# Expert stages: the second SAGE layer's normalized rows on ScalarE, the residual one VectorE stage sooner, the similarity copies ahead of the exponentials

## The chip, the cores and the metric

One NeuronCore of a Trainium2 chip runs the whole program. The metric is the device time of one execution in microseconds. Before the change it was 1030.85 us, the median of 3 runs (1030.76 to 1032.33).

## The reference, cut to what matters

Four blocks with residuals over 1250 nodes of width 512: two SAGE graph layers, a product-key expert layer (PEER), a GIN graph layer, and an attention layer whose number of key heads a router chooses. The change lies where the second SAGE layer meets the expert layer:

```python
x = x + _L0_gnn_ref(_layernorm(x), edge_index, ...)   # its last step: relu(mean @ Wl1.T + bl1 + h @ Wr1.T)
x = x + _L0_ffn_ref(_layernorm(x)[None], w_q, keys, down, up)[0]

def peer_forward(x, w_q, keys, down, up):             # 8 heads, 2 x 256 keys, top 16
    q = x @ w_q * (1.0 / np.sqrt(1.0 + BN_EPS))
    sim = einsum('pbnhd,hkpd->pbnhk', queries, keys)
    v0, i0 = top_k(sim[0], 16)
    v1, i1 = top_k(sim[1], 16)
    all_scores = v0[..., :, None] + i0[..., None, :]
    scores, pk_indices = top_k(all_scores, 16)
    h = gelu(einsum('bnd,bnhkd->bnhk', q, down[pk_indices]))
    h = h * softmax(scores)
    return einsum('bnhk,bnhkd->bnd', h, up[pk_indices])
```

The layer norm is over 512 columns, (x - mean) / sqrt(var + 1e-5). The row that is meant here is that norm's result for one tile of 125 nodes.

## The kernel before, in words

The 1250 nodes are 10 tiles of 125 rows. The kernel first builds a dense count matrix of the edges and runs the first SAGE layer (to about 168 us), then the expert stages, then the GIN layer, the router and the attention. Everything is written for each engine as a list in program order, with semaphores by hand; there is no planner. An engine runs its list strictly in order, so an instruction that waits holds up all behind it.

The expert stages are a software pipeline of 13 stages. `all_steps` runs `peer_step(t)` for t = 0, 1, 2 written out, 3 to 9 as a hardware loop, 10 to 12 written out. In stage t four tiles are worked on: tile t gets the second SAGE layer, its residual, its norm and the transposed row; tile t-1 gets its query, similarities, hidden values and top-16 searches; tile t-2 gets the search among the pair sums, exponentials, masks, weights and diagonals; tile t-3 gets the expert output, the residual and the next layer's norm. `there(t - n)` leaves out what does not exist at the ends.

VectorE's list in a stage: the eight pick stages of tile t-2 (`pick_stage`, L1418 and L1420), then `TOP_ORDER`, ten pieces of the search of tile t-1 numbered n = 0 to 9 (`top_stage`: L1388 best eight, L1390 their places, L1392 replacing them). Pieces n = 4 and n = 5 are the replacements of the two halves, n = 6 is a best-eight piece. In between stand `mean_T2` (after n = 1, the neighbours' mean for tile t), `inv_sums` (after n = 2, softmax sums and their inverses, which need ScalarE's `chosen_exps`) and `x1_piece`: 0 residual with relu (L1358, waits for TensorE's layer output `s1_dense`), 1 and 2 the statistics (L1363, L1367), all after n = 5, and 3 the normalized row (L1371), after n = 6. GpSimd makes the inverse deviation between them (`inv_std`, an addition and a power of -1/2).

ScalarE's list: query copy (`queries_S`, L927), exponentials of half 0 (`exps`, L949 and L953), copy of transposed SAGE rows (`rows_T`, L919), copy of the similarities of half 0 (`sims`, L933), exponentials of half 1, hidden values (L939), mask of half 0 (L961), similarities of half 1, mask of half 1, `chosen_exps` (L966), `tanh` (L943), copy of the expert output (`up_S`, L985), `diagonals` (L974, waits for the inverse sums), the next layer's norm (`norm_high`, six instructions from L829 to L843 with GpSimd's `norm_scale` in their middle), copy of the transposed row (`front`, L923), weights (L980).

TensorE's list: query matmuls (L1773), SAGE rows, similarities of half 0 (L1826), hidden values, similarities of half 1, the expert output `up` (L1856), the SAGE layer (L1766 twice and a bias, L1640), the neighbour sum of tile t+1 (L1717, not in the last stages), `back_upper` (L1836, waits for the diagonals), the transposes of the row (`front_rows`, L1636, wait for the semaphore `x1_norm`), `back_lower` (L1836). The similarities of half 1 wait until ScalarE has copied half 0, since both use the same PSUM banks. From stage 10 on TensorE fills in with parts of the GIN sums (L1735).

GpSimd's list: `pair_scores` of both halves (L691 to L705; VectorE's first pick of a half waits for its L700), coefficients (L762), GELU's end (L756), in stages 10 and 11 `own_counts` (L679), `shift` (L733), `chosen` half 0 (L713, waits for mask 0), `gelu_tile` (L740, L743, L745; tanh waits for the last), `chosen` half 1, `residual2` (L766, `norm_high` waits for it), `lower_rows` (L723), `gelu_half` (L750), `norm_scale` (L627, L630), `inv_std` for the row (L618, L621), `norm_low` (L635, waits for L843).

Of the kernel before, what the change touches and what calls it, by code (L numbers as in the profile page):

```python
# [18 lines left out]
ALU = mybir.AluOpType  # L19
ACT = mybir.ActivationFunctionType  # L20
# [3 lines left out]
ROWS = 125  # L24
# [26 lines left out]
LN_EPS = 1e-5  # L51
# [6 lines left out]
FREE = 1  # L58
# [11 lines left out]
def build(nc, a, out):  # L70

    ctx = ExitStack()
    with ctx:
# [6 lines left out]
        ds = bass.ds  # L80
# [5 lines left out]
        xs = sb("xs", [128, TILES, D])  # L86
# [14 lines left out]
        row = sb("row", [128, D])  # L101
# [364 lines left out]
        def there(t):  # L466
            return not isinstance(t, int) or 0 <= t < TILES
# [122 lines left out]
        def _(g):  # L590
# [23 lines left out]
            def inv_std(n, dve_sem, dve_at, sem_out, b):  # L614
# [6 lines left out]
                nc.gpsimd.tensor_tensor(rstd[0:ROWS, b:b + 1], rstd[0:ROWS, b:b + 1], nhalf[0:ROWS, 0:1], ALU.pow  # L621
                                        ).then_inc(sem_out, 1)

            def norm_scale(t, act_sem, pool_sem):
                g.wait_ge(act_sem, 6 * t + 3)
                g.nop(nofuse=True)
                nc.gpsimd.tensor_scalar(ln_s[0:ROWS, 3:4], ln_s[0:ROWS, 2:3], 1.0 / D, LN_EPS, ALU.mult, ALU.add  # L627
                                        ).then_inc(pool_sem, 1)
                g.wait_ge(pool_sem, 2 * t + 1)
                nc.gpsimd.tensor_tensor(ln_s[0:ROWS, 3:4], ln_s[0:ROWS, 3:4], nhalf[0:ROWS, 0:1], ALU.pow  # L630
                                        ).then_inc(pool_sem, 1)
# [137 lines left out]
            def peer_step(t):  # L769
                if there(t - 2):  # L770
                    pair_scores(t - 2, 0)
                    pair_scores(t - 2, 1)
                if there(t - 3):
                    coefficients(t - 3)
                if there(t - 2):
                    gelu_end(t - 2)
                    if isinstance(t, int) and t == TILES:
                        own_counts(own_h, 0)
                    elif isinstance(t, int) and t == TILES + 1:
                        own_counts(own_l, 1)  # L780
                    shift(t - 2)
                    chosen(t - 2, 0)
                if there(t - 1):
                    gelu_tile(t - 1)
                if there(t - 2):
                    chosen(t - 2, 1)
                if there(t - 3):
                    residual2(t - 3)
                if there(t - 2):
                    lower_rows(t - 2, 0)  # L790
                    lower_rows(t - 2, 1)
                if there(t - 1):
                    gelu_half(t - 1)
                if there(t - 3):
                    norm_scale(t - 3, ln3_act, ln3_pool)
                if there(t):
                    inv_std(2 * t, x1_dve, 3 * t + 3, x1_rstd, 0)
                if there(t - 3):
                    norm_low(t - 3, xA, ln3_act, ln3_done)

# [18 lines left out]
        def _(act):  # L819
# [96 lines left out]
            def rows_T(t):  # L916
                act.wait_ge(s1_tr, t + 1)
                act.wait_ge(f_q, t + FREE)
                nc.scalar.copy(colB[:, :, :], psTr).then_inc(s1_trT, 1)  # L919

            def front(t):
                act.wait_ge(f_tr, t + 1 + FREE)
                nc.scalar.copy(colB[:, :, :], psTr).then_inc(f_trT, 1)  # L923
# [63 lines left out]
            def peer_step(t):  # L987
                if there(t - 1):
                    queries_S(t - 1)
                if there(t - 2):  # L990
                    exps(t - 2, 0)
                if there(t):
                    rows_T(t)
                if there(t - 1):
                    sims(t - 1, 0)
                if there(t - 2):
                    exps(t - 2, 1)
                if there(t - 1):
                    hidden(t - 1)
                if there(t - 2):  # L1000
                    mask(t - 2, 0)
                if there(t - 1):
                    sims(t - 1, 1)
                if there(t - 2):
                    mask(t - 2, 1)
                    chosen_exps(t - 2)
                if there(t - 1):
                    tanh(t - 1)
                if there(t - 3):
                    up_S(t - 3)  # L1010
                if there(t - 2):
                    diagonals(t - 2)
                if there(t - 3):
                    norm_high(t - 3, xs, xA, ln3_act, ln3_pool, ln3_done)
                if there(t):
                    front(t)
                if there(t - 2):
                    weights_S(t - 2)
# [119 lines left out]
        def _(v):  # L1138
# [214 lines left out]
            def x1_piece(t, piece):  # L1353

                if piece == 0:
                    v.wait_ge(s1_dense, t + 1 + FREE)
                    v.wait_ge(x_again, 16 * t + 16)
                    nc.vector.scalar_tensor_tensor(xs[0:ROWS, ds(t, 1), :], psOut.unsqueeze(1), 0.0,  # L1358
                                                   xres[0:ROWS, :].unsqueeze(1), ALU.max, ALU.add).then_inc(x1_dve, 1)
                elif piece == 1:  # L1360
                    v.wait_ge(x1_dve, 3 * t + 1)
                    v.nop(nofuse=True)
                    nc.vector.bn_stats(st[0:ROWS, 0, :], xs[0:ROWS, ds(t, 1), :]).then_inc(x1_dve, 1)  # L1363
                elif piece == 2:
                    v.wait_ge(x1_dve, 3 * t + 2)
                    v.nop(nofuse=True)
                    nc.vector.bn_aggr(mv[0:ROWS, 0, :], st[0:ROWS, 0, :]).then_inc(x1_dve, 1)  # L1367
                else:
                    v.wait_ge(x1_rstd, 2 * t + 2)
                    v.wait_ge(f_tr, t + FREE)  # L1370
                    nc.vector.tensor_scalar(row[0:ROWS, :].unsqueeze(1), xs[0:ROWS, ds(t, 1), :], mv[0:ROWS, 0, 0:1],  # L1371
                                            rstd[0:ROWS, 0:1], ALU.subtract, ALU.mult).then_inc(x1_norm, 1)

            def top_stage(t, s, k):

# [54 lines left out]
            def peer_step(t):  # L1430

                if there(t - 2):
                    for s_, k in PICK_ORDER:
                        pick_stage(t - 2, s_, k)
                for n, (s_, k) in enumerate(TOP_ORDER):
                    if there(t - 1):
                        top_stage(t - 1, s_, k)
                        if n == 8:
                            top_index(t - 1, 0)
                        elif n == 9:  # L1440
                            top_index(t - 1, 1)
                    if there(t) and n == 1:
                        mean_T2(t)
                    if there(t - 2) and n == 2:
                        inv_sums(t - 2)
                    if there(t) and n == 5:
                        x1_piece(t, 0)
                        x1_piece(t, 1)
                        x1_piece(t, 2)
                    if there(t) and n == 6:  # L1450
                        x1_piece(t, 3)

            all_steps(v, peer_step)
            v.wait_ge(x2_done, TILES + FREE)
# [693 lines left out]
```

## Time and profile before

| | |
|---|---|
| median of 3 runs | 1030.85 us |
| the profiled execution | 1030.69 us |
| its span, first to last instruction | 1027.9 us |
| mean granted TensorE clock | 0.989 |
| busy: TensorE, VectorE, ScalarE, GpSimd | 969.1, 666.0, 451.8, 213.2 us |
| stages 3 to 9 (loop) | 242.03 to 430.94 us |
| stages 10 and 11 begin | 430.94 and 455.51 us |

The page gives busy time for each engine and, in forty slices, when each was busy; a slice is 25.7 us. Busy shares over the whole span mix stages with different limits, so a change in one stage is read from the timeline of that stage. In a timeline a row gives the start and the length of an instruction, and behind it in brackets how long its engine had been idle and what released it; a row without brackets followed at once. An instruction's length overlaps the next one's by about 0.1 us on ScalarE and VectorE, so that what it costs its engine is the distance between two starts.

### The profile page before, as it was taken

What the parts mean: (1) busy time and instruction counts of PE and PEld (TensorE: products, weight loads), DVE (VectorE), ACT (ScalarE), POOL (GpSimd) and SP (SyncE); (2) the same over time, 40 slices, a digit from 0 to 9 for tenths busy, and PEclk for the clock granted to TensorE, in tenths of its full rate; (3) what the DMA queues carried; (4) which work ended last, traced back from release to release, by engine and by line L of the source; (5) the groups of instructions that cost most, each with busy time, mean ns of one, the idle gap of its engine ahead of it and who ended that gap; (6) DMA issues with size and microseconds to landing.
All of it is one profiled execution on the core that took longest, in us unless ns stands there. A gap on an engine that the chain in (4) does not pass through costs nothing.

```text
span 1027.9 us, 21560 instructions
## 1 busy us (share of the span) xinstructions
PE 969.1 (94%) x7340; PEld 701.4 (68%) x7340; DVE 666.0 (65%) x1954; ACT 451.8 (44%) x1034; POOL 213.2 (21%) x357
## 2 busy tenths in 40 slices
PE   4999998989999999897999899999999999999997
PEld 2555566657777777587777545547888878888875
DVE  6999662499999999990132354306676666766663
ACT  6535311144555555464211333315555555555552
POOL 3211000155666666774000000000000000000000
PEclk9999999999999999899999899999999999999999
DMA  5600100000000000220000053200000000000000
GB/s 139 173 2 1 52 12 1 12 12 12 11 10 10 10 10 11 82 79 3 1 1 3 0 156 67 50 1 1 2 10 10 10 10 0 10 10 10 10 0 21
DMA packets 23405, 26.29 MB, mean 26 GB/s; under 512 B 7752, under 2 KB 14152, under 8 KB 23346
## 3 DMA queue, kind: packets, MB, share of 16 engines
q1 hardware_dynamic: 23345, 25.48, 8.9%
q8 instruction: 40, 0.66, 0.3%
q14 instruction: 20, 0.16, 0.1%
HBM read 19.06 MB, written 2.56 MB: 21 GB/s over the span
## 4 chain that ended last, share of the span: by engine, by line
PE 67%; DVE 22%; issue 5%; ACT 3%; DMA 1%; DVEq 1%; POOL 1%; SPq 0%; ACTq 0%; POOLq 0%
PE ps L1766 11%; PE ps L2090 10%; PE ps L2073 8%; PE ps L1998 7%; DVE i L1390 6%; PE ps L2048 5%; PE ps L1773 5%; PE ps L2049 4%; PE ps L1786 4%; DVE v L1388 4%; DVE work L1420 4%; PE ps L1662 3%; PE ps L1673 3%; DVE z L1418 3%; DVE work L1392 3%
## 5 line engine op out<-in xcount | busy, mean ns | idle before, releaser
L1092 ACT ACTIVATE adj<-ps,nmax 125x226 f32<-125x226 f32 (+3 forms) x160 | 123.6, 778 | 103.7 <-DVE nmax L1555 89.7
L1555 DVE TENSOR_REDUCE nmax<-ps 125x1 f32<-125x1250 f32 x80 | 115.7, 1446 | 32.0 <-PE ps L2049 31.0
L2073 PEld LDWEIGHTS ps<-ident,adj 125*125 125x125 f32 x800 | 118.4, 187 | 17.7 <-issue 0.8
L2073 PE MATMUL ps<-ident,adj 125*125 125x125 f32 x800 | 128.1, 274 | 0.7 <-DVE wC L1571 0.3
L813 POOL COPY adj<-rinv 125x512 f32<-125x512 f32 x10 | 6.1, 613 | 426.8 <-DVE rinv L1593 426.8
L1766 PE MATMUL ps<-wD,colB 128*125 128x512 f32 x200 | 91.2, 599 | 1.7 <-DVE colB L1588 0.9
L2048 PE MATMUL ps<-adj,regA 128*125 128x512 f16 (+2 forms) x240 | 84.8, 353 | 1.3 <-ACT adj L1092 1.2
L2049 PE MATMUL ps<-adj,regA 128*125 128x512 f16 (+2 forms) x240 | 81.0, 338 | 0.0
L1766 PEld LDWEIGHTS ps<-wD,colB 128*125 128x125 f32 x200 | 36.1, 187 | 44.7 <-issue 44.7
L1390 DVE FIND_INDEX8 i<-v,work 125x8 uint32<-125x256 f32 x160 | 64.0, 419 | 0.0
L1388 DVE MAX8 v<-work 125x8 f32<-125x256 f32 x160 | 55.2, 411 | 11.3 <-ACT work L933 11.3
L1459 DVE TENSOR_TENSOR xs<-xs,ps 125x512 f32 (+1 forms) x10 | 6.9, 688 | 76.3 <-PE ps L1640 76.3
L2090 PE MATMUL ps<-wA,work 125*64 125x125 f32 x400 | 51.5, 275 | 0.0
L2090 PE MATMUL ps<-wB,work 125*64 125x125 f32 x400 | 51.5, 275 | 0.0
L2090 PE MATMUL ps<-regB,work 125*64 125x125 f32 x400 | 51.4, 275 | 0.0
L2090 PE MATMUL ps<-wC,work 125*64 125x125 f32 x400 | 51.4, 275 | 0.0
L1717 PEld LDWEIGHTS ps<-adj,regB 125*128 125x128 f16 x800 | 46.7, 99 | 6.4 <-DVE regB L1327 2.7
L1735 PEld LDWEIGHTS ps<-adj,regA 125*128 125x128 f16 x800 | 45.0, 97 | 7.2 <-issue 5.1
L1717 PE MATMUL ps<-adj,regB 125*128 (+1 forms) x800 | 47.5, 222 | 2.2 <-DVE regB L1327 2.2
L1735 PE MATMUL ps<-adj,regA 125*128 125x125 f16 x800 | 45.9, 218 | 3.9 <-issue 2.4
L2090 PEld LDWEIGHTS ps<-wC,work 125*64 125x64 f32 x400 | 42.1, 136 | 4.7 <-issue 0.2
L2090 PEld LDWEIGHTS ps<-wA,work 125*64 125x64 f32 x400 | 42.0, 136 | 4.7
(267 smaller groups left out, 2109.9 us busy)
## 6 DMA issues: line engine op xcount, KB each, us to landing
xres<-in_x SPq DMA_DIRECT2D x10, 250.0 KB
out_x<-adj SPq DMA_DIRECT2D x10, 250.0 KB
adj<-adj SPq DMA_DIRECT2D x8, 208.5 KB, 4.0
regA<-in_x SPq DMA_DIRECT2D x1, 1500.0 KB
wA<-in_Wl0T SPq DMA_DIRECT2D x1, 1024.0 KB, 13.5
wB<-in_Wr0T SPq DMA_DIRECT2D x1, 1024.0 KB, 19.0
wC<-in_Wl1T SPq DMA_DIRECT2D x1, 1024.0 KB, 16.5
wD<-in_Wr1T SPq DMA_DIRECT2D x1, 1024.0 KB, 18.6
```

Of the source, the lines that this page charges most:

```text
L1092: nc.scalar.activation(probs[h % 2][:, lo:hi], psScore(h % 2)[:, lo:hi], ACT.Exp, bias=nmax[0:ROWS, h:h + 1], accum_out=psum_p[0:ROWS, i, ...
L1388: last = nc.vector.max(best, keys)
L1390: last = nc.vector.max_index(i16[0:ROWS, h, eight], best, keys)
L1555: nc.vector.tensor_reduce(nmax[0:ROWS, h:h + 1], psScore(h % 2), X, ALU.max, negate=True).then_inc(a_max, 1)
L1717: return mm(psAgg[:, f, :], x[0:ROWS, k, i, 128 * f:128 * f + 128], counts(k)[0:ROWS, at], start=start, stop=stop)
L1735: return mm(psSum[t][:, f, :], xA[0:ROWS, k, i, 128 * f:128 * f + 128], counts(k)[0:ROWS, t * ROWS:(t + 1) * ROWS], start=start, stop=stop)
L1766: last = mm(o, lhs[:, f, :], w[:, f, :], start=start and f == 0, stop=stop and f == FC - 1)
L1998: return mm(o, w[:, f, 128 * c:128 * c + 128], x4T[:, f, at], start=f == 0, stop=f == FC - 1)
L2048: mm(o, q, key_h[:, h, lo:hi], start=True, stop=False)
L2049: last = mm(o, q, key_l[:, h, lo:hi], start=False, stop=True)
L2073: last = tr(psTP[bank][:, ROWS * (k - lo):ROWS * (k - lo + 1)], probs[h % 2][:, ROWS * k:ROWS * (k + 1)], idr)
L2090: last = mm(psPV[DHEAD * i:DHEAD * (i + 1), c, :], vals[:, k, DHEAD * h:DHEAD * (h + 1)], probT[h % 4][:, k, :], start=k == 0, stop=k == T ...
```

## The change

On VectorE the three first pieces of `x1_piece` stand after n = 4 instead of n = 5, the fourth is gone, and the second statistics instruction waits also for `x1_norm` of the tile before. On GpSimd `x1_scale` takes the place of `inv_std` in the stage: it makes the inverse deviation and also the negated mean times it, four instructions instead of two. On ScalarE `x1_row` makes the row in one activation with both as scale and bias, behind `norm_high` and ahead of `front`. Also on ScalarE the order of the first part of a stage is new: queries, SAGE rows, similarities 0, exponentials 0, similarities 1, exponentials 1, hidden values, masks 0 and 1.

```diff
--- before.py
+++ after.py
@@ -621,6 +621,17 @@
                 nc.gpsimd.tensor_tensor(rstd[0:ROWS, b:b + 1], rstd[0:ROWS, b:b + 1], nhalf[0:ROWS, 0:1], ALU.pow
                                         ).then_inc(sem_out, 1)
 
+            def x1_scale(t):
+
+                g.wait_ge(x1_dve, 3 * t + 3)
+                g.nop(nofuse=True)
+                nc.gpsimd.tensor_scalar(rstd[0:ROWS, 0:1], mv[0:ROWS, 0, 1:2], LN_EPS, None, ALU.add).then_inc(x1_rstd, 1)
+                nc.gpsimd.tensor_scalar(mv[0:ROWS, 1, 0:1], mv[0:ROWS, 0, 0:1], -1.0, None, ALU.mult).then_inc(x1_rstd, 1)
+                g.wait_ge(x1_rstd, 4 * t + 1)
+                nc.gpsimd.tensor_tensor(rstd[0:ROWS, 0:1], rstd[0:ROWS, 0:1], nhalf[0:ROWS, 0:1], ALU.pow).then_inc(x1_rstd, 1)
+                g.wait_ge(x1_rstd, 4 * t + 3)
+                nc.gpsimd.tensor_tensor(rstd[0:ROWS, 1:2], mv[0:ROWS, 1, 0:1], rstd[0:ROWS, 0:1], ALU.mult).then_inc(x1_rstd, 1)
+
             def norm_scale(t, act_sem, pool_sem):
                 g.wait_ge(act_sem, 6 * t + 3)
                 g.nop(nofuse=True)
@@ -794,7 +805,7 @@
                 if there(t - 3):
                     norm_scale(t - 3, ln3_act, ln3_pool)
                 if there(t):
-                    inv_std(2 * t, x1_dve, 3 * t + 3, x1_rstd, 0)
+                    x1_scale(t)
                 if there(t - 3):
                     norm_low(t - 3, xA, ln3_act, ln3_done)
 
@@ -918,6 +929,13 @@
                 act.wait_ge(f_q, t + FREE)
                 nc.scalar.copy(colB[:, :, :], psTr).then_inc(s1_trT, 1)
 
+            def x1_row(t):
+                act.wait_ge(x1_rstd, 4 * t + 4)
+                act.wait_ge(f_tr, t + FREE)
+                act.nop(nofuse=True)
+                nc.scalar.activation(row[0:ROWS, :].unsqueeze(1), xs[0:ROWS, ds(t, 1), :], ACT.Identity,
+                                     bias=rstd[0:ROWS, 1:2], scale=rstd[0:ROWS, 0:1]).then_inc(x1_norm, 1)
+
             def front(t):
                 act.wait_ge(f_tr, t + 1 + FREE)
                 nc.scalar.copy(colB[:, :, :], psTr).then_inc(f_trT, 1)
@@ -987,21 +1005,20 @@
             def peer_step(t):
                 if there(t - 1):
                     queries_S(t - 1)
-                if there(t - 2):
-                    exps(t - 2, 0)
                 if there(t):
                     rows_T(t)
                 if there(t - 1):
                     sims(t - 1, 0)
+                if there(t - 2):
+                    exps(t - 2, 0)
+                if there(t - 1):
+                    sims(t - 1, 1)
                 if there(t - 2):
                     exps(t - 2, 1)
                 if there(t - 1):
                     hidden(t - 1)
                 if there(t - 2):
                     mask(t - 2, 0)
-                if there(t - 1):
-                    sims(t - 1, 1)
-                if there(t - 2):
                     mask(t - 2, 1)
                     chosen_exps(t - 2)
                 if there(t - 1):
@@ -1013,6 +1030,7 @@
                 if there(t - 3):
                     norm_high(t - 3, xs, xA, ln3_act, ln3_pool, ln3_done)
                 if there(t):
+                    x1_row(t)
                     front(t)
                 if there(t - 2):
                     weights_S(t - 2)
@@ -1361,15 +1379,11 @@
                     v.wait_ge(x1_dve, 3 * t + 1)
                     v.nop(nofuse=True)
                     nc.vector.bn_stats(st[0:ROWS, 0, :], xs[0:ROWS, ds(t, 1), :]).then_inc(x1_dve, 1)
-                elif piece == 2:
+                else:
                     v.wait_ge(x1_dve, 3 * t + 2)
+                    v.wait_ge(x1_norm, t + FREE)
                     v.nop(nofuse=True)
                     nc.vector.bn_aggr(mv[0:ROWS, 0, :], st[0:ROWS, 0, :]).then_inc(x1_dve, 1)
-                else:
-                    v.wait_ge(x1_rstd, 2 * t + 2)
-                    v.wait_ge(f_tr, t + FREE)
-                    nc.vector.tensor_scalar(row[0:ROWS, :].unsqueeze(1), xs[0:ROWS, ds(t, 1), :], mv[0:ROWS, 0, 0:1],
-                                            rstd[0:ROWS, 0:1], ALU.subtract, ALU.mult).then_inc(x1_norm, 1)
 
             def top_stage(t, s, k):
 
@@ -1443,12 +1457,10 @@
                         mean_T2(t)
                     if there(t - 2) and n == 2:
                         inv_sums(t - 2)
-                    if there(t) and n == 5:
+                    if there(t) and n == 4:
                         x1_piece(t, 0)
                         x1_piece(t, 1)
                         x1_piece(t, 2)
-                    if there(t) and n == 6:
-                        x1_piece(t, 3)
 
             all_steps(v, peer_step)
             v.wait_ge(x2_done, TILES + FREE)
```

## Rows read from the trace of the kernel before

**Rows 1.** The chain of waits, 330 to 360 us: shares by engine and line

```profile
by line: DVE i L1390 20.1%; DVE v L1388 17.8%; DVE work L1420 16.8%; issue 15.5%; DVE z L1418 10.7%; DVE work L1392 8.9%; DVE st L1363 2.4%; DVE xs L1358 2.0%; DVE colA L1344 1.9%; POOL i16f L691 0.8%; DVE zsum L1425 0.7%; DVEq L1344 0.5%; 
```

**Rows 2.** Busy time by stretch: us, each engine (instructions), TensorE's granted clock, DMA share, GB/s

```profile
242.03:269.07 27.04, 26.32 (x205) 19.02 (x205) 25.94 (x121) 15.36 (x38) 17.21 (x29) 1.00 0.04 11
...
425.90:427.00 1.10, 1.06 (x5) 1.06 (x6) 1.10 (x6) 0.00 (x0) 1.00 (x1) 0.50 0.83 322
```

**Rows 3.** Timeline, VectorE, one stage: start, us, line, operation, out<-in, count [idle before<-releaser]

```profile
338.04 0.07 DVE L1392 MATCH_VALUE_LOAD work<-v,work 125x8 f32 x1
...
341.18 0.68 DVE L1358 SCALAR_TENSOR_TENSOR xs<-ps,xres 125x512 f32 x1
...
344.26 0.53 DVE L1371 TENSOR_SCALAR row<-xs,mv,rstd 125x512 f32 x1
344.71 0.08 DVE L1390 MATCH_VALUE_LOAD i<-v,work 125x8 f32 x1
...
350.19 0.91 DVE L1418 MAX8 z<-work 125x8 f32<-125x136 f32 x4 [0.47 <-POOL i16f L691]
```

**Rows 4.** Timeline, TensorE, the same stage

```profile
338.06 0.38 PE L1640 MATMUL ps<-biases,ones_b 65*125 65x512 bf16 x1
...
344.84 0.65 PE L1636 MATMUL ps<-ident,row 125*128 125x125 f32 x4
...
351.61 1.13 PE L1826 MATMUL ps<-wB,colA 64*125 64x512 f32 x4 [0.32 <-ACT colA L927]
```

**Rows 5.** Timeline, GpSimd, end of stage 10

```profile
452.07 1.16 POOL L635 TENSOR_TENSOR regA<-norm_x,regA 125x512 f16<-125x512 f32 x1 [2.36 <-ACT regA L843]
...
453.79 0.24 POOL L694 TENSOR_TENSOR work<-v,work 125x32 f32<-125x32 f32 x1 [0.37 <-DVE work L1398]
...
454.23 1.05 POOL L700 TENSOR_TENSOR work<-v,i16f 125x512 f32<-125x512 f32 x1
```

**Rows 6.** Timeline, ScalarE, one stage and the start of the next

```profile
333.93 0.41 ACT L943 ACTIVATE gt<-gt 128x250 f32<-128x250 f32 x1 [1.63 <-POOL gt L745]
...
336.60 2.43 ACT L974 ACTIVATE diag<-ident,rz 125x125 f32<-125x125 f32 x8 [1.78 <-DVE rz L1428]
...
342.67 0.72 ACT L841 ACTIVATE norm_x<-norm_x,ln_s 125x512 f32<-125x512 f32 x1
343.52 0.62 ACT L843 CAST regA<-norm_x 125x512 f32 x1
...
350.89 0.59 ACT L927 ACTIVATE colA<-ps 128x500 f32<-128x500 f32 x1 [3.21 <-PE ps L1773]
...
354.16 1.00 ACT L933 COPY work<-ps 125x1024 f32<-125x1024 f32 x1
...
356.84 0.75 ACT L961 ACTIVATE work<-work,nhalf 125x544 f32<-125x544 f32 x1
```

**Rows 7.** Timeline, TensorE, end of stage 9 and stage 10

```profile
425.94 1.09 PE L1636 MATMUL ps<-ident,row 125*128 125x125 f32 x4 [3.70 <-DVE row L1371]
...
438.41 1.13 PE L1826 MATMUL ps<-wB,colA 64*125 64x512 f32 x4
```

**Rows 8.** Timeline, ScalarE, stage 10

```profile
434.73 0.59 ACT L927 ACTIVATE colA<-ps 128x500 f32<-128x500 f32 x1 [3.88 <-PE ps L1773]
...
444.54 2.43 ACT L974 ACTIVATE diag<-ident,rz 125x125 f32<-125x125 f32 x8 [0.29 <-DVE rz L1428]
...
451.38 0.62 ACT L843 CAST regA<-norm_x 125x512 f16<-125x512 f32 x1
```

**Rows 9.** Timeline, GpSimd, one steady stage

```profile
357.67 1.34 POOL L713 TENSOR_TENSOR work<-work 125x544 f32<-125x544 f32 x1 [0.16 <-ACT work L961]
```

**Rows 10.** Timeline, ScalarE, start of stage 3

```profile
242.95 0.59 ACT L927 ACTIVATE colA<-ps 128x500 f32<-128x500 f32 x1 [3.21 <-PE ps L1773]
```

**Rows 11.** Timeline, VectorE, stage 10 and start of stage 11

```profile
441.02 1.41 DVE L1388 MAX8 v<-work 125x8 f32<-125x256 f32 x4 [0.71 <-ACT work L933]
...
455.51 0.91 DVE L1418 MAX8 z<-work 125x8 f32<-125x136 f32 x4
```

## The prediction

> **What bounds the kernel now.** The page's slices show TensorE near full everywhere but VectorE at 9 in slices 9 to 18, the expert stages. The chain of waits says who is late there: over one steady stage it runs through VectorE's top-16 searches and little else, ScalarE and TensorE absent [rows 1]. The stage table agrees: 27.04 us a stage, VectorE busy 25.94, ScalarE 15.36, GpSimd 17.21 [rows 2]. TensorE is as busy (26.32) but has short waits in every stage. VectorE's timeline shows its only idle, 0.47 us, where the loop turns over [rows 3]. I count a stage from there: 323.15, 350.19 and so on, seven loop stages (3 to 9), ahead of them stages 0 to 2, behind them 10 to 12. Outside these stages nothing is edited, and I let it keep its length.
>
> **VectorE's part.** The row goes away: from 344.26 to 344.71 is 0.45 us [rows 3]. The added wait ahead of the second statistics instruction is for a row of a stage earlier, long done; it costs its issue, 0 to 0.1, I take 0.03. So 0.42 a stage in stages 1 to 9, where nothing else holds VectorE: at most 3.8 us. The residual moves ahead of four of the eight replacements, which take 3.14 us from 338.04 to 341.18 [rows 3], so VectorE asks for the layer's output 1.6 us sooner. TensorE ended it at 338.44 [rows 4] (bias, 338.06 + 0.38), 2.7 us ahead of the old asking; 1.1 us of cover is left.
>
> **GpSimd's part.** Two one-column instructions more. The nearest row, 32 columns, is 0.24 us [rows 5]; four of that size are 1 us, four of its 512-column kind (1.05) are 4.2. The statistics end some 18.3 us into the stage, ScalarE comes to the row at about 22 (below), so both prices but the very highest are covered. I take 0.
>
> **ScalarE's part, where the weight lies.** The row now stands behind the third layer norm's six instructions and ahead of TensorE's transposes, and the order in front is new: copy of the first similarities, exponentials 0, copy of the second, exponentials 1, hidden, mask 0. GpSimd's first `chosen` waits for mask 0, the GELU polynomial queues behind it, tanh waits for that, and behind tanh on ScalarE come the up copy, the diagonals, the layer norm, the row. Before, this line had slack: the diagonals waited for VectorE's sums and the row was VectorE's. Now it closes into a ring: row, transposes, queries, similarities, mask, tanh, diagonals, norm, next row. I add it up from q, the start of the query copy (350.89 [rows 6]):
> - q to the copy of the second similarities, free of the first copy's delay: the last-stage rows give 438.41 - 434.73 = 3.68 to the matmuls [rows 7, 8], 0.08 more in the loop (351.61 - 350.89 = 0.72 to the first matmuls, there 0.64), and 1.13 + 0.05 until they are done: 4.94 [rows 4, 6].
> - copy, exponentials, hidden, to mask 0: 354.16 to 356.84 is this very sequence, 2.68 [rows 6].
> - mask 0 to `chosen`: 0.83; `chosen` to tanh: 330.63 (357.67 less 27.04) to 333.93, 3.30 [rows 6, 9].
> - tanh and up copy: 0.41 plus about 0.57, less the overlap of neighbours: estimate 0.82.
> - diagonals to the norm's last instruction, with GpSimd's answer between: 336.60 to 343.52, 6.92; that instruction 0.62 less 0.09 overlap, 0.53 [rows 6].
> - the row: an activation of 512 columns takes 0.62 with no column operand and 0.72 with one [rows 6]; it has two. Bounds 0.72 and 0.94, I take 0.83, one more step of the same size. To TensorE 0.08.
>
> Sum 20.93. Transposes, back half and queries, next loop turn: 344.84 to 350.89, 6.05 [rows 4, 6]. The ring is 26.98 us. VectorE alone would now need 26.62. So the ring sets the pace and 0.36 of the 0.42 saved a stage is given back: VectorE runs ahead for some three stages, then meets the layer's output late (the 1.1 us of cover) and waits there, which costs nothing more.
>
> The Trainium skill (ScalarE: Activation LUTs, What ACT_TABLE_LOAD costs) prices each per-partition pointer operand at about 93 ns, which makes the row 0.80; by that figure the ring is 0.03 shorter, 0.2 us in all.
>
> **Start.** In stage 2 TensorE is held by VectorE's mean and goes on into the transposes later than the row is ready, so only stage 1's 0.42 counts: the first ring's q is 242.95 - 0.42 = 242.53 [rows 10]. In stage 0 the longer row lies beside TensorE's sum.
>
> **Loop.** Six rings and 20.93: 242.53 + 161.88 + 20.93 = 425.34 for the last transposes, old 425.94 [rows 7]: 0.60 sooner.
>
> **Stage 10.** The transposes of stage 9 follow an idle of 3.70 us, and the granted clock there is 0.50, the 1.2 GHz level [rows 2, 7]; from them to the queries took 434.73 - 425.94 = 8.79 instead of 6.05 [rows 7, 8]. The idle stays (about 4.0), so I keep 8.79: q = 434.13. Before, only 0.71 us of VectorE's time hung on the copies here [rows 11]. Now, in this order: 4.86 + 2.68 + 0.83 + 3.30 + 0.82 = 12.49 to the diagonals, 6.84 to the norm's last instruction [rows 8], 0.69 to GpSimd's `norm_low` (451.38 to 452.07), 1.40 to its next work (453.79 less 452.07 and less the 0.37 idle, plus a wait's 0.05), 0.44 to the pair scores, 1.05 for these, 0.08 to VectorE [rows 5, 8]. That is q + 22.99 = 457.12 for stage 11's first pick, old 455.51 [rows 11]. There the norm had half a microsecond of cover (0.37 idle and 0.2 behind the pair scores); the diagonals that stood at 444.54 now stand at 446.62, and the 2.1 us eat it. VectorE idles instead, nearly 2 us. From the pick on, order and lengths are the old ones: +1.6 us at the end.
>
> The profiled execution took 1030.69 (span 1027.9 and 2.8 around it), 0.16 below the median. 1030.69 + 1.61 = 1032.3, the forecast: +0.15%. A measurement of this kernel can tell about 0.2% (2.06 us) from no change, so this is formally no change, near the edge of slower.
>
> **Rivals.**
> 1. Offloading simply pays: VectorE stays the bound to the end, 9 x 0.42 = 3.8 less: 1026.9. For it: VectorE has 25.94 of 27.04 busy, ScalarE 15.36 [rows 2]. Against it: the ring, where every wait is on a row, and stage 10, where the old cover is half a microsecond. In a sentence beside: the Trainium skill (Perfetto Trace Analysis, Optimizing Scalar/DVE Operations) says that offloading to ScalarE may make sense where VectorE is saturated; by it the gain would be this one. The saturation agrees with the trace, the free ScalarE only by its busy sum. 10%.
> 2. The ring is shorter than I add up (0.82 and 0.83 are estimates, waits may overlap), VectorE keeps the pace through the loop, stage 10 still turns bad. Then the last transposes come 3.4 sooner, and stage 10 takes 22.99 - 20.78 = 2.2 more from q: -1.2, 1029.5. 18%.
> 3. The other side, one mechanism: the low clock of stage 9 lasts longer. TensorE now idles before the back half too, waiting for later diagonals. If all from the transposes to the queries runs at 1.2 GHz, 5.9 us become 11.7, 2.9 more than 8.79: +4.5, 1035.2. It decides from 0.5 us more than 8.79 on. For it: the idle is longer by 0.3 and has a second gap ahead. Against: in the old run the clock was already down when the transposes began. 17%.
> Forecast: 55%, with its own spread of about 1.2 us (six rings at 0.1 each and 0.5 for stage 10), so some 1031.1 to 1033.5. A third of it lies over 1032.9.
>
> **Numbers.** Faster by over 0.2%: rival 1 and a little of rival 2, 0.12. Slower by over 0.2%: rival 3 and a third of the forecast, 0.35. Within: 0.53. Range 1029.0 to 1035.0: leaves out rival 1 and the far part of rival 3.
>
> **What would show it.** Right: no VectorE row; ring of 27.0 us between query copies; VectorE idle ahead of the residual late in the loop, with TensorE named; diagonals released by ScalarE's own queue and not by the sums; in stage 10 the diagonals near 446.6, `norm_low` near 454, and VectorE idle 2 us ahead of its first pick of stage 11. Wrong: stages of 26.6 us with only the loop's 0.47 idle; that pick before 455; a query copy of stage 10 later than 436 with the clock at 0.50 all the way.

## The result and the profile after

The changed kernel takes 1033.29 us, median of 17 runs (1030.95 to 1036.38); the kernel before, run beside it, 1031.17 (1029.42 to 1032.33). The ratio is 1.0022, with a 95% interval of 1.0015 to 1.0028: slower by 2.3 us, where +1.5 was forecast. The time lies inside the range, but just over the 0.2% that I had called no change, with the interval on both sides of that bound. The profiled execution took 1033.84 us, its span is 1032.1.

From the page of the changed kernel, busy time by engine and the chain's shares:

```profile
PE 971.1 (94%) x7340; PEld 703.8 (68%) x7340; DVE 662.9 (64%) x1944; ACT 460.6 (45%) x1044; POOL 215.0 (21%) x377
...
PE 69%; DVE 17%; issue 6%; ACT 5%; POOL 2%; DMA 1%; DVEq 1%; SPq 0%; ACTq 0%; POOLq 0%
```

The chain over the whole span gained ScalarE (3% before, 5% now) and lost VectorE (22% before, 17% now): the work moved, and so did part of the wait. VectorE's steady stage answers [rows 2, 3]. Stretches of the changed kernel, columns as in [rows 2]:

```profile
228.00:230.00 2.00, 2.00 (x4) 0.79 (x3) 1.97 (x11) 0.53 (x2) 2.00 (x3) 0.54 0.00 0
...
323.57:350.38 26.81, 25.79 (x203) 18.79 (x202) 25.64 (x121) 16.21 (x39) 17.08 (x29) 1.00 0.03 9
...
490.00:500.00 10.00, 8.54 (x91) 8.41 (x92) 0.00 (x0) 2.19 (x6) 0.00 (x0) 0.83 0.02 3
```

A stage is 0.2 us shorter than the 27.04 of before, and VectorE is busy for 25.64 of it. The other two lines show where the clock is down: at 228 to 230 us (0.54) and at 490 to 500 us (0.83). Before, both stretches had 1.00.

The ring can be read off ScalarE. Its timeline in the changed kernel, over one turn:

```profile
337.62 0.41 ACT L961 ACTIVATE gt<-gt 128x250 f32<-128x250 f32 x1 [2.55 <-POOL gt L756]
...
338.40 2.43 ACT L992 ACTIVATE diag<-ident,rz 125x125 f32<-125x125 f32 x8
...
345.32 0.62 ACT L854 CAST regA<-norm_x 125x512 f32 x1
345.85 0.81 ACT L936 ACTIVATE row<-xs,rstd 125x512 f32 x1
...
352.76 0.59 ACT L945 ACTIVATE colA<-ps 128x500 f32<-128x500 f32 x1 [3.21 <-PE ps L1785]
...
357.69 1.01 ACT L951 COPY work<-ps 125x1024 f32<-125x1024 f32 x1 [0.42 <-PE ps L1838]
...
360.38 1.39 ACT L979 ACTIVATE work<-work,nhalf 125x544 f32<-125x544 f32 x2
```

The diagonals (L992) stand right behind tanh and the up copy, with no idle: VectorE's sums no longer release them, as they did in [rows 6]. The row (L936) takes 0.81 us behind the norm. By the Trainium skill's figures (ScalarE: Activation LUTs, What ACT_TABLE_LOAD costs) the estimate for two pointer operands is 0.80; the trace agrees.

Stage 10. TensorE's timeline of the changed kernel, answering [rows 7]:

```profile
427.33 1.10 PE L1648 MATMUL ps<-ident,row 125*128 125x125 f32 x4 [3.77 <-ACT row L936]
```

ScalarE's, answering [rows 8]:

```profile
436.05 0.59 ACT L945 ACTIVATE colA<-ps 128x500 f32<-128x500 f32 x1 [3.80 <-PE ps L1785]
...
448.44 2.43 ACT L992 ACTIVATE diag<-ident,rz 125x125 f32<-125x125 f32 x8
...
455.28 0.62 ACT L854 CAST regA<-norm_x 125x512 f16<-125x512 f32 x1
```

and VectorE's, answering [rows 11]:

```profile
442.04 1.49 DVE L1402 MAX8 v<-work 125x8 f32<-125x256 f32 x4 [1.63 <-ACT work L951]
...
459.04 0.91 DVE L1432 MAX8 z<-work 125x8 f32<-125x136 f32 x4 [2.25 <-POOL work L711]
```

VectorE waits 2.25 us for GpSimd's pair scores, where it waited for nothing measurable before. The first pick of stage 11 stands 22.99 us behind the query copy, as the prediction summed it.

**Where the time is.** The stage section begins 0.73 us later in this profile (169.28 against 168.55), which no edit explains; between kernels of this study that start varies from 168.3 to 171.2. So places below are counted from it.

| place | before | after | difference |
|---|---|---|---|
| query copy of stage 3 | 74.40 | 75.86 | +1.46 |
| query copy of stage 9 | 236.41 | 237.28 | +0.87 |
| transposes of stage 9 | 257.39 | 258.05 | +0.66 |
| query copy of stage 10 | 266.18 | 266.77 | +0.59 |
| first pick of stage 11 | 286.96 | 289.76 | +2.80 |
| first matmul behind the stages | 320.34 | 323.90 | +3.56 |
| from there to the span's end | 539.0 | 538.9 | -0.1 |

The loop gives back 0.59 of a loss at the start, the last two stages lose again. With the 0.73 this is the 4.2 between the spans; the medians are only 2.1 apart, since one profiled execution is one draw from a spread of several us.

### The profile page after: what moved, and what is told of

It reads as the page before. It is cut to its first block, busy times and chain, and to the rows that moved or that the text cites. A ratio compares the mean times of both kernels' runs of the same rounds, so it can differ in the third digit from the quotient of the medians.

```text
span 1032.1 us, 21594 instructions
## 1 busy us (share of the span) xinstructions
PE 971.1 (94%) x7340; PEld 703.8 (68%) x7340; DVE 662.9 (64%) x1944; ACT 460.6 (45%) x1044; POOL 215.0 (21%) x377
## 4 chain that ended last, share of the span: by engine, by line
PE 69%; DVE 17%; issue 6%; ACT 5%; POOL 2%; DMA 1%; DVEq 1%; SPq 0%; ACTq 0%; POOLq 0%
PE ps L1778 11%; PE ps L2102 9%; PE ps L2085 8%; PE ps L2010 7%; PE ps L1785 5%; PE ps L2060 5%; PE ps L2061 4%; PE ps L1798 4%; DVE i L1404 3%; PE ps L1674 3%; DVE v L1402 3%; DVE work L1434 3%; PE ps L1685 3%; DVE z L1432 2%; PE ps L1747 2%
## 5 line engine op out<-in xcount | busy, mean ns | idle before, releaser
L1848 PE MATMUL ps<-diag,work 125*128 125x125 f32 x320 | 40.9, 284 | 5.5 <-issue 5.5
```

## The loss at the start

TensorE's timeline around the layer's second half of stage 2; before:

```profile
220.40 1.13 PE L1826 MATMUL ps<-wB,colA 64*125 64x512 f32 x4 [0.97 <-ACT work L933]
221.45 3.70 PE L1766 MATMUL ps<-wD,colB 128*125 128x512 f32 x8
226.75 3.70 PE L1766 MATMUL ps<-wC,colA 128*125 128x512 f32 x8 [1.60 <-DVE colA L1344]
```

and after:

```profile
219.33 1.13 PE L1838 MATMUL ps<-wB,colA 64*125 64x512 f32 x4
220.39 3.70 PE L1778 MATMUL ps<-wD,colB 128*125 128x512 f32 x8
227.40 5.39 PE L1778 MATMUL ps<-wC,colA 128*125 128x512 f32 x8 [3.31 <-DVE colA L1362]
```

The earlier copy of the first similarities takes away TensorE's wait of 0.97 us. TensorE runs ahead and idles 3.31 us in one piece ahead of `wC`, since VectorE's mean comes when it came. Then the same eight matmuls take 5.39 instead of 3.70: the granted clock is 0.54 in that stretch (above), most of it at 1.2 GHz. A wait removed from an engine with slack became an idle that cost 1.7 us of real time, and the ring has nowhere to absorb it. It is no chance of one execution: the profiles of experiments 1 and 7, which have the new order too, show 5.39 us behind idles of 2.63 and 3.11.

## The experiments

Each was timed in five rounds beside the kernel before; ratios are against that. Places are counted from the start of the stage section.

**1. The order alone.** The kernel before with ScalarE's new order; row and residual stay.

```
 queries_S(t - 1)
-exps(t - 2, 0)
 rows_T(t)
 sims(t - 1, 0)
+exps(t - 2, 0)
+sims(t - 1, 1)
 exps(t - 2, 1)
 hidden(t - 1)
 mask(t - 2, 0)
-sims(t - 1, 1)
 mask(t - 2, 1)
```

> The kernel before with ScalarE's new order alone; the row stays on VectorE. Theory A (the order is what costs: mask 0, tanh, the diagonals and the norm come later): VectorE keeps its 27.04 us a stage, since the row does not hang on ScalarE, but in stage 10 the chain from the query copy to the first pick of stage 11 is 22.99 instead of 20.78, and TensorE's longer idle in stage 2 may let its clock fall as in the changed kernel: 2 to 4 us slower than before. Rival B (the order is harmless, it is the row on ScalarE that costs): within 0.5 us of before.

1033.59 us, ratio 1.0022 (1.0013 to 1.0030). TensorE at the place of the loss, and VectorE's first pick of stage 11:

```profile
227.60 5.39 PE L1765 MATMUL ps<-wC,colA 128*125 128x512 f32 x8 [2.63 <-DVE colA L1343]
...
457.33 0.91 DVE L1417 MAX8 z<-work 125x8 f32<-125x136 f32 x4 [1.63 <-POOL work L700]
```

The order alone costs what the whole change costs, with the same 5.39 us and the same kind of wait ahead of stage 11. In the loop the two differ: here the queries start 1.54 late in stage 3, 0.73 in stage 4 and 0.1 from stage 5 on, because VectorE, still 27.03 us a stage, sets the pace and the rest has slack. In the changed kernel the loss stays. Of the cost, the first matmul behind the stages has 1.1 us in this profile; the rest lies behind it, where the clock differs between profiles (experiment 5).

**2. The row alone.** The changed kernel with ScalarE's old order (experiment 1's diff, reversed).

> The changed kernel with ScalarE's old order: row on ScalarE, residual one stage sooner. Theory A: the ring through ScalarE is about 1.7 us shorter than VectorE's stage and does not bind; VectorE sets 26.8 us a stage (0.23 less than before, as the changed kernel's trace shows), stage 10 as before: 1.5 to 2.2 us faster than before. Rival B (ScalarE is too late with the row in any order): stages of 26.9 or more and a late stage 10, 1 us or more slower than before.

1028.41 us, ratio 0.9973 (0.9962 to 0.9985): 2.8 us faster. Stages of 26.80, `wC` 3.70 us long behind 1.43 of idle, no new wait ahead of stage 11, queries of stage 9 1.4 us sooner than before. So moving the row pays, and the order costs 2.3 us without it and 5 with it (1.0022 against 0.9973).

**3. The residual sooner, alone.** The kernel before with the residual and both statistics instructions one place ahead.

```
-if there(t) and n == 5:
+if there(t) and n == 4:
     x1_piece(t, 0)
```

> The kernel before with the residual and the statistics after the fifth piece of the search instead of the sixth, row still on VectorE after the seventh. Theory A: nothing is shorter or later, within 0.5 us of before. Rival: VectorE meets the layer's output too early and waits, 0.3 us or more a stage, 3 us slower.

1031.49 us, ratio 1.0000 (0.9992 to 1.0009); the query copies of all loop stages stand within 0.01 us of those of before. This part is free and, alone, useless.

This profile shows one thing more. TensorE's work in stages 9 and 10 is that of the kernel before, behind the same idle of 3.70 us, and still the query copy of stage 10 comes 1.22 us sooner: from the transposes of stage 9 it took 7.57 us at a mean clock of 0.79, before 8.79 at 0.67. So for how long the clock stays down there differs from profile to profile. Of the ten profiles with no filler at that place, six have 7.5 to 7.7 us (experiments 1, 2, 3, 7, 10 and 11) and four 8.6 to 8.9 (before, changed, 6 and 9).

**4. The idles filled, too much.** The changed kernel with unread matmuls of 512 columns on TensorE, six ahead of `wC` in stage 2 and eight ahead of the transposes of stage 9; their results go nowhere. TensorE's own loop ends with stage 8 and its stage 9 is written out, so that the test on t holds there.

```
+def keep_warm(n):
+    for _ in range(n):
+        mm(psUp, wA[:, 0, 0:ROWS], wA[:, 0, :], start=True, stop=True)
 to_rows(psOut, colB, wD, stop=False)
+if isinstance(t, int) and t == 2:
+    keep_warm(6)
...
+if isinstance(t, int) and t == TILES - 1:
+    pe.wait_ge(b_upS, t - 3 + 1 + FREE)
+    keep_warm(8)
```

> The changed kernel plus matmuls whose result nobody reads, into an expert-output bank that is free there: 6 of 512 columns in stage 2 ahead of the layer's second half, where TensorE idled 3.31 us, and 8 in stage 9 ahead of the transposes, where it idled 3.77. Theory (the fallen clock costs: 1.8 us in stage 2, 2.7 us between the transposes of stage 9 and the query copy of stage 10): the granted clock stays at 1.00 in both places, the query copy of stage 3 comes 1.5 to 1.9 us sooner, the pick of stage 11 another 2.2 sooner: 3 to 4 us faster than the changed kernel, 1 to 2 us faster than before. Rival (the ring and the late stage 10 are the whole loss, the clock falls anyway or elsewhere): as slow as the changed kernel, 2 us over before.

1033.32 us, ratio 1.0025 (1.0015 to 1.0035): no gain. TensorE's timeline:

```profile
223.57 5.31 PE L1819 MATMUL ps<-wA 128*125 128x512 f32 x12
228.72 3.60 PE L1778 MATMUL ps<-wC,colA 128*125 128x512 f32 x8
...
422.93 7.03 PE L1819 MATMUL ps<-wA 128*125 128x512 f32 x16
```

Each runs as two passes of 0.43 us, so six fill 5.3 us and overrun an idle of 3.3. The clock was kept (`wC` 3.60), and the overrun ate the gain; the eight in stage 9 ran 7.03 us in an idle of 3.77. The size was wrong; experiment 5 mends it.

**5. The same, sized to the idles:** three and four.

> As e4, with the unread matmuls cut to what the idles hold: e4's trace shows that each takes 0.86 us (two passes of 0.43), so 6 and 8 ran 5.2 and 6.9 us, past the idles of 3.31 and 3.77. Now 3 (2.6 us) in stage 2 and 4 (3.4 us) in stage 9. Theory: the clock stays at 1.00 in both places and nothing is late by them; the query copy of stage 3 comes 1.8 us sooner than in the changed kernel, that of stage 10 another 2.7, VectorE's 2.25 us of idle ahead of stage 11 goes: 3 to 4 us faster than the changed kernel, 1 to 2 us faster than before. Rival (the clock is not worth this, the ring alone is the loss): within 0.5 us of the changed kernel.

1032.72 us, ratio 1.0010 (1.0000 to 1.0021). Against the changed kernel the query copy of stage 3 is 1.70 us sooner, that of stage 10 4.43, the first pick of stage 11 4.46. Six loop stages stay at 26.90. So the start's loss is the idle's, with the low clock behind it, and the ring hands it on undiminished. But the first matmul behind the stages is only 2.57 sooner, and the time by 0.6 (medians) to 1.2 us (ratios), with intervals that overlap. Some 2 us more are lost behind the stages. Stretches from the first matmul there to one and the same VectorE instruction some 120 us on (a subtraction, L1537 before), in the kernel before, in this one and in experiment 11:

```profile
488.89:609.80 120.91, 114.20 (x800) 84.74 (x801) 39.67 (x80) 29.48 (x77) 7.79 (x20) 0.96 0.09 27
...
490.11:612.95 122.84, 116.61 (x802) 86.39 (x801) 39.68 (x81) 29.49 (x77) 7.85 (x20) 0.94 0.09 27
...
489.36:615.49 126.13, 118.48 (x800) 88.16 (x801) 39.68 (x81) 29.54 (x77) 7.88 (x20) 0.92 0.09 26
```

The other engines are busy for the same time to 0.1 us; the stretch is longer where the clock (0.96, 0.94, 0.92) is lower. In all thirteen profiles of this study its length times its clock is 115.1 to 115.9 us, and from its end to the span's end it is 418.0 to 418.1. So what takes gain back here is the clock, in this one stretch. What lowers it there was not found.

**6. A filler for VectorE.** Experiment 2 with two pieces of the search exchanged, so that (4,0) no longer follows the value search (3,0) on whose result it waits.

```
-TOP_ORDER = [(0, 0), (0, 1), (1, 0), (1, 1), (2, 0), (2, 1), (3, 0), (4, 0), (3, 1), (4, 1)]
+TOP_ORDER = [(0, 0), (0, 1), (1, 0), (1, 1), (2, 0), (3, 0), (2, 1), (4, 0), (3, 1), (4, 1)]
```

> e2 (row on ScalarE, old order there) with VectorE's pieces (2,1) and (3,0) exchanged, so that (4,0) no longer follows the piece whose result it reads. Theory (without the row between them, (4,0) waits 0.2 us for (3,0)): the stage falls from 26.8 to 26.6 us, 1.4 to 1.8 us faster than e2, 4 to 4.5 us faster than before. Rival (the pause is the end of any four best-eights, or ScalarE's row becomes the bound): within 0.4 us of e2.

1028.38 us, ratio 0.9968 (0.9957 to 0.9979). Stages of 26.60 instead of 26.80, as expected, so 1.2 us over six. But 1.4 to 1.8 us were expected against experiment 2, and the time shows 0.5, with intervals that overlap. In the profiles 0.9 goes in stage 10: from transposes to queries it took 8.61 us at the low clock, in experiment 2 7.67, the two lengths that experiment 3 describes.

**7. The same exchange in the changed kernel.**

> The changed kernel with the same exchange of (2,1) and (3,0). Theory (the ring through ScalarE sets 26.9 us a stage whatever VectorE needs): query copies still 26.90 us apart, VectorE now waits somewhere in each stage, time within 0.5 us of the changed kernel. Rival (VectorE is the bound there too, at 26.85): 1.5 us faster than the changed kernel.

1033.54 us, ratio 1.0023 (1.0013 to 1.0032), query copies 26.92 apart. VectorE's timeline, ahead of the residual:

```profile
366.44 0.69 DVE L1376 SCALAR_TENSOR_TENSOR xs<-ps,xres 125x512 f32 x1 [0.23 <-PE ps L1652]
```

VectorE's work is 0.2 shorter and the stage is not: it waits 0.23 for the layer's output instead. This is the plainest sign of the ring: its length is 26.9 us, whatever VectorE needs.

**8. Experiment 2 with four unread matmuls in stage 9.**

> e2 with 4 unread matmuls in stage 9 only. Theory: the query copy of stage 10 comes 2.7 us sooner, but with the old order only VectorE's idle behind the similarity copies (0.71 us in the kernel before) hangs on it: 0.3 to 1 us faster than e2. Rival (the low clock costs 2.7 us in any order): 2 us or more faster than e2.

1030.45 us, ratio 0.9995 (0.9986 to 1.0004): 2 us slower than experiment 2, against expectation. The query copy of stage 10 came 1.64 us sooner, but the first pick of stage 11 only 0.08: in that order VectorE did not wait for it. Behind the stages the stretch of experiment 5 took 126.16 us at a clock of 0.92, in experiment 2 121.66 at 0.95. But this profile is that of the slowest of eleven executions (1033.77 us), so how much of it the median has is not known, and the 2 us stay unexplained.

**9. Experiment 2 with the residual in its old place** (experiment 3's diff, reversed).

> e2 with the residual and the statistics back behind the sixth piece: only the row moves to ScalarE. Theory (VectorE sets the stage, the earlier residual only gives the row a margin): the row's scale and bias are ready 1.6 us later, the transposes about 0.4 us later in a stage, still ahead of what VectorE needs: stages of 26.8, within 0.5 us of e2. Rival (the earlier residual is what makes e2 fast): a stage of 27.0 or more, 2 us slower than e2.

1030.31 us, ratio 0.9988 (0.9979 to 0.9997), 1.5 us slower than experiment 2, where at most 0.5 was expected. The intervals just overlap. The loop is the same (26.80). In the profile the loss is made in stage 1, where this edit makes the row late. TensorE's timeline there in experiment 2, and in this kernel:

```profile
209.49 0.65 PE L1649 MATMUL ps<-ident,row 125*128 125x125 f32 x4 [0.40 <-ACT row L936]
210.80 3.84 PE L1786 MATMUL ps<-colB,wA 128*128 128x125 f32 x32 [0.67 <-ACT colB L941]
```

```profile
209.75 0.65 PE L1649 MATMUL ps<-ident,row 125*128 125x125 f32 x4 [1.98 <-ACT row L936]
211.06 5.46 PE L1786 MATMUL ps<-colB,wA 128*128 128x125 f32 x32 [0.67 <-ACT colB L941]
```

TensorE idles 1.98 us instead of 0.40, and the query matmuls behind take 5.46 instead of 3.84; the granted clock is 0.66 from 210 to 215 us, in experiment 2 1.00. From the query copy of stage 1 to that of stage 3 it is 51.25 us, in experiment 2 49.87, so 1.38 more. Experiment 10, whose aggregate is late too, shows the same 5.46 behind an idle of 1.47. (The 8.87 us from the transposes of stage 9 to the queries, against 7.67, are the two lengths of experiment 3.) The residual one place sooner, of no use alone, pays at the start once the row is on ScalarE.

**10. Experiment 6 with the aggregate behind the next search.** 

```
     x1_piece(t, 1)
+if there(t) and n == 5:
     x1_piece(t, 2)
```

> e6 with the second statistics instruction behind the following best-eight piece, so that it no longer waits for the first one's result. Theory: 0.1 us less a stage, 26.5, the row 1.3 us later but still in time: 0.5 to 1 us faster than e6, 3.5 to 4.5 faster than before. Rival (the transposes now come too late and the second similarities hold VectorE): stages of 26.6 or more, as slow as e6 or slower.

1025.05 us (1024.19 to 1026.71), ratio 0.9941 (0.9928 to 0.9955): 6.1 us faster than the kernel before, the best of all. VectorE's timeline in experiment 6, and in this kernel:

```profile
338.45 0.69 DVE L1382 BATCH_NORM_STATS2 st<-xs 125x6 f32 x1
339.28 0.18 DVE L1387 BATCH_NORM_AGGREGATE mv<-st 125x2 f32<-125x6 f32 x1
339.45 1.41 DVE L1403 MAX8 v<-work 125x8 f32<-125x256 f32 x4
340.78 0.07 DVE L1407 MATCH_VALUE_LOAD work<-v,work 125x8 f32 x1
```

```profile
336.12 0.69 DVE L1382 BATCH_NORM_STATS2 st<-xs 125x6 f32 x1
336.73 1.39 DVE L1403 MAX8 v<-work 125x8 f32<-125x256 f32 x4
338.04 0.16 DVE L1387 BATCH_NORM_AGGREGATE mv<-st 125x2 f32<-125x6 f32 x1
338.12 0.06 DVE L1407 MATCH_VALUE_LOAD work<-v,work 125x8 f32 x1
```

From the statistics to the replacement's value load it was 2.33 us and is 2.00. The aggregate waited for the instruction just ahead of it (0.83 from start to start, against 0.61 for the search that waits for nothing) and now costs 0.08 instead of 0.17. I had expected 0.1 a stage and 0.5 to 1 us in all; it is 0.35, stages of 26.25, and the ratio gained 0.0027, 2.8 us, with intervals that do not overlap. In the profiles the queries of stage 9 come 1.9 us sooner than in experiment 6 and its transposes 2.3; 0.9 more lies behind them at the low clock (7.67 us against 8.61), which this edit does not explain.

**11. The changed kernel with three unread matmuls in stage 2 alone.**

> The changed kernel with 3 unread matmuls in stage 2 alone. Theory (the ring hands a delay at its start on to the end): query copy of stage 3 sooner by 1.7 us as in e5, still 1.7 sooner in stages 9 and 10, first pick of stage 11 sooner by 1.7: 1 to 1.8 us faster than the changed kernel, 0.5 to 1 us slower than before. Rival (a later place gives the 1.7 us back): within 0.5 us of the changed kernel.

1033.26 us, ratio 1.0016 (1.0006 to 1.0027). TensorE's timeline:

```profile
223.54 2.74 PE L1819 MATMUL ps<-wA 128*125 128x512 f32 x6
227.03 3.70 PE L1778 MATMUL ps<-wC,colA 128*125 128x512 f32 x8 [0.75 <-DVE colA L1362]
```

`wC` takes 3.70 again; queries of stage 3 1.69 us sooner, of stage 9 1.67, of stage 10 2.75, the pick of stage 11 2.76. The ratio gained 0.0006, 0.6 us, and the intervals overlap. Of the 2.75 in stage 10, 1.09 is the other length at the low clock (7.63 us against 8.72), though nothing there differs from the changed kernel. The idle in stage 2 therefore explains the late start, but its removal doesn't bring its price back in the total: behind the stages this profile, of the second slowest of twelve executions (1035.32 us), has the 126.13 us shown in experiment 5.

## Why the prediction came out as it did

The ring, the late wait in the loop and the new wait ahead of stage 11 came as said. Two terms missed, one agreement is luck, and the total stands 1 us over the forecast.

- **The ring.** Predicted 26.98 us between query copies, measured 26.90. Its pieces: query to second similarities 4.93 (4.94), to mask 0 2.69 (2.68), mask to `chosen` 0.83 (0.83), `chosen` to tanh 3.31 (3.30), tanh to diagonals 0.78 (0.82), norm 6.92 (6.92), row 0.81 (0.83), transposes to queries 6.05 (6.05). That the waits of the steady loop add up like this is shown by experiment 7. Rival 2, the shorter ring, falls.
- **VectorE's saving: the step "So 0.42 a stage" failed.** Experiment 2, where VectorE sets the pace, has stages of 26.80: 0.24 saved. The row of 0.45 us had stood between the value search (3,0) and the index search (4,0), which waits for its result. After, in VectorE's timeline of the changed kernel:

```profile
343.38 1.40 DVE L1402 MAX8 v<-work 125x8 f32<-125x256 f32 x4
344.89 0.09 DVE L1404 MATCH_VALUE_LOAD i<-v,work 125x8 f32 x1
```

  From search to value load it is 1.51 us; before, search to row was 342.93 to 344.26, 1.33. The 0.18 between is a pause that the row had filled. Hence VectorE and ring came out nearly level (26.80 and 26.90), and VectorE ran ahead by 0.1 us a stage and not by 0.36. The wait for the layer's output that I announced for late in the loop came, and is small. VectorE's timeline of the changed kernel, the last replacement and the residual in stages 6 and 7:

```profile
339.69 0.41 DVE L1406 MATCH_REPLACE8 work<-v,work 125x256 f32<-125x256 f32 x1
340.02 0.68 DVE L1376 SCALAR_TENSOR_TENSOR xs<-ps,xres 125x512 f32 x1
...
366.49 0.41 DVE L1406 MATCH_REPLACE8 work<-v,work 125x256 f32<-125x256 f32 x1
366.90 0.69 DVE L1376 SCALAR_TENSOR_TENSOR xs<-ps,xres 125x512 f32 x1
```

  From start to start it is 0.33 us up to stage 6, and 0.41 and 0.42 in stages 7 and 8. The residual follows the end of TensorE's bias by 0.52 us in stage 3, 0.28 in stage 6 and 0.26 from stage 7 on, as in experiment 7, where it waits for it (0.25). The first picks stand 26.81 us apart up to stage 6, then 26.88 and 26.91: from there the ring sets VectorE's pace. No bracket shows this, since the replacement's own length covers the 0.08 us.
- **Start: the step "only stage 1's 0.42 counts" failed, and weighs most.** Predicted 0.42 sooner than before, measured 1.46 later, a miss of 1.88. I had looked at what TensorE waits for in stage 2, and not at what happens to its idle and its clock once the wait ahead of it is gone. Experiments 1 and 11 show it: the fall of the clock comes with the order, and with the idle cut to 0.75 us the matmuls are back at 3.70. That is 1.69 of the 1.88 (experiment 11); the 0.19 left is about the pause of 0.18 above. At the query copies this is shown; in the total experiment 11 gained 0.6 us, which the noise covers.
- **Loop and stage 9.** Six rings measured 0.46 shorter than predicted and the last piece 0.16, which hid a part of that miss.
- **Stage 10.** Transposes to queries 8.72 us (8.79). This agreement is luck: six other profiles have 7.5 to 7.7 behind the same kind of idle (experiment 3), one of them experiment 11, which has the changed kernel's stage 9. Queries to diagonals 12.39 (12.49), to the pick 22.99 (22.99). The cover of half a microsecond was eaten as said, and the new wait ahead of stage 11 is 2.25 us (nearly 2). With the misses above, 1.88 - 0.46 - 0.16 - 0.07 = +1.19 at the query copy, the pick is +2.80 instead of +1.61.
- **Behind stage 11.** I took order and lengths as the old ones. From the pick to the first matmul behind the stages it is 34.14 us, before 33.38. The clock makes the difference, and not the change's lists: experiments 4 and 11, which have these lists here, measure 33.38 and 33.46 at a mean clock of 1.00, as the kernel before has it, while this profile has 0.97, and experiment 3, with the lists of before, 34.37 at 0.92.
- **GpSimd's part.** The four instructions take 0.23, 0.23, 0.57 and 0.19 us and end 0.85 ahead of the row (below): covered, as taken.
- **Rival 1**, offloading pays, is what experiment 2 shows for the row alone, at 2.8 us; in the changed kernel the new order takes it away. The Trainium skill's rule (Perfetto Trace Analysis, Optimizing Scalar/DVE Operations) agrees with experiment 2 and not with the change as a whole. **Rival 3**, a longer low clock in stage 9, did not occur (8.72 us at a mean clock of 0.68; the query copy of stage 10 at 436.05 touches its sign of 436, but not with 0.50 all the way). The clock cost came in stage 2 instead, a place that no rival named.

GpSimd's timeline in the changed kernel, stage 9:

```profile
424.28 0.23 POOL L628 TENSOR_SCALAR rstd<-mv 125x1 f32<-125x1 f32 x1
...
425.43 0.19 POOL L633 TENSOR_TENSOR rstd<-mv,rstd 125x1 f32<-125x1 f32 x1
426.78 1.16 POOL L646 TENSOR_TENSOR regA<-norm_x,regA 125x512 f32 x1 [1.16 <-ACT regA L854]
```

They end at 425.62; ScalarE's row starts at 426.47.

**What stays open.** The total follows the upstream gain only in part. Experiments 5, 8 and 11 put the queries of stage 10 1.6 to 4.4 us sooner. Experiment 5 got 0.6 to 1.2 us for it, 11 got 0.6, and 8 lost 2. In each profile the stretch behind the stages took longer than in the kernel it is compared with, at a lower clock: 122.84 and 126.13 us against 120.88 of the changed kernel for 5 and 11, 126.16 against 121.66 of experiment 2 for 8; for experiment 1, 1.7 us of its profile's loss lie there (122.64 against 120.91). That this stretch's length follows the clock is read from thirteen profiles; what lowers the clock, and how much of it the median executions have, was not tested. How the changed kernel's 2.3 us divide in the total is therefore shown only for the order as a whole (experiments 1 and 2), and at the places of the table for its parts.

## What to carry to other kernels

Before moving work onto an engine that is half idle, close the loop: follow from the moved instruction round to its own next start, add up the pieces, and compare the sum with the stage, since busy shares don't show it. A copy moved ahead to release an engine earlier was worth nothing here, as that engine had slack, and cost 1.7 us at its place, as it turned two short idles of TensorE into one of 3.3. When an instruction is taken out of a tight queue, look whether it stood between a producer and the one that waits for it; exchanging neighbours around such a place brought 0.2 and 0.35 us a stage; with the row moved and ScalarE's old order kept, the kernel is 6.1 us faster than before.

## What was not expected of the hardware

- A VectorE instruction that waits for the one just ahead of it started 0.18 to 0.22 us later here than one that doesn't (1.51 against 1.33 behind four value searches, 0.83 against 0.61 behind the statistics).
- GpSimd's addition at the end of the norm takes 1.16 us in the loop of the changed kernel (L646). Before, it took 1.46 in the loop (L635), where VectorE's row ran beside it (344.35 beside 344.26), and 1.16 in stage 10 [rows 5], where it didn't. Experiment 1 has both in one loop. Its GpSimd timeline, stages 3 and 6:

```profile
265.65 1.16 POOL L635 TENSOR_TENSOR regA<-norm_x,regA 125x512 f32 x1 [1.64 <-ACT regA L843]
...
345.33 1.46 POOL L635 TENSOR_TENSOR regA<-norm_x,regA 125x512 f32 x1 [0.37 <-ACT regA L843]
```

  In stage 3 VectorE's row is over when the addition starts, in stage 6 it runs beside it for 0.44 us. The same instruction is 0.3 us longer beside the row.
- The low clock behind the idle of stage 9 gave two lengths, 7.5 to 7.7 and 8.6 to 8.9 us, with the same work.
- An fp32 matmul of 512 columns that nothing waits for took two passes of 0.43 us at the full clock, so a filler has to be sized from the trace.
